# Loads of the mixed image issued one at a time, in an 8-core two-layer spectral network

### What does this kernel compute?

```python
p_attn = jax.nn.softmax(scores, axis=-1)
av = jnp.einsum('bnts,bnsk->bntk', p_attn, vf)
av = av.reshape(B, nh, T, H, W).transpose(0, 2, 1, 3, 4).reshape(B * T, nh, H, W)
p = _fno_layer(av, Pcw, Psw, H, W)          # spectral path + skip path over all pixels
a = _inorm(p + xa, attn_w, attn_b)
an = _inorm(a, norm2_w, norm2_b)
m = _fno_layer(an, m0cw, m0sw, H, W, inner_norm=True, act=True)
m = _fno_layer(m, m1cw, m1sw, H, W, inner_norm=True, act=False)
out = _inorm(m, mon_w, mon_b) + a
```

### Which lines change?

Each of the four loads of the mixed image, from the second on, is issued only when the one before it has landed. The size, the pieces and the order of the loads are as before, and so is the wait of their reader.

```diff
                 for k in range(2):
                     sp.wait_ge(pix_saved[k], 16 * QUADS // 2)
                 for w in range(4):
+                    if w >= 1:
+                        sp.wait_ge(pix_in, 16 * w)
                     sp.dma_start(gn.rearrange("w (t y) -> w t y", y=N)[w::4], mix_d[:, :, :, :, w, :].rearrange("i h j t y -> (i h j) t y")).then_inc(pix_in, 16)
```

### What did one profiled run look like?

How to read it: one execution, slowest core, us unless ns; L and a number is a source line. 1 busy time by engine, 2 the same in 40 slices (tenths; PEclk the granted TensorE clock), 3 DMA queues, 4 the chain that set the end, 5 groups by cost and what they waited for, 6 DMA issues and landing times. The chain is left out here.

```text
span 448.2 us, 11050 instructions; the slowest of 8 cores (438.5 to 448.2 us)
## 1 busy us (share of the span) xinstructions
PE 346.7 (77%) x4670; PEld 214.1 (48%) x4670; DVE 305.8 (68%) x644; ACT 162.0 (36%) x500; POOL 73.8 (16%) x43
## 2 busy tenths in 40 slices
PE   0589766566666568877686898999897978999887
PEld 0564333223333335544343775444564755777653
DVE  2669678635599885666628759952263667997886
ACT  3652111101111111222119416654552231656764
POOL 1000000000000009990076000006500000200003
PEclk9988678758888888899989888875787785888799
DMA  8999999999999999999910210651127000000004
GB/s 233 323 339 330 339 344 344 329 336 334 339 341 339 340 342 330 334 338 328 314 57 1 95 48 3 147 93 48 53 93 187 7 1 0 3 0 1 0 25 165
DMA packets 22273, 85.43 MB, mean 191 GB/s; under 512 B 1680, under 2 KB 10000, under 8 KB 13904
## 3 DMA queue, kind: packets, MB, share of 16 engines
q1 hardware_dynamic: 21136, 80.18, 54.6%
q10 hardware_dynamic: 1088, 4.54, 3.0%
HBM read 78.43 MB, written 6.29 MB: 189 GB/s over the span
## 5 line engine op out<-in xcount | busy, mean ns | idle before, releaser
L485 PE MATMUL banks<-bulk 128*32 128x256 f32 x1040 | 82.8, 442 | 59.4 <-ACT bulk L556 36.2
L292 POOL TENSOR_TENSOR bulk<-coef,cst 128x1024 f32<-128x1024 f32 x33 | 64.7, 1994 | 253.9 <-DVE coef L726 165.4
L556 ACT COPY bulk<-banks 64x128 f32<-64x128 f32 x130 | 35.1, 270 | 150.1 <-PE banks L466 149.3
L619 DVE TENSOR_TENSOR twin<-banks,cst 128x512 f32<-128x512 f32 x65 | 45.0, 692 | 56.9 <-PE banks L485 55.7
L485 PEld LDWEIGHTS banks<-bulk 128*32 128x32 f32 x1040 | 34.2, 120 | 90.3 <-ACT bulk L556 51.4
L622 DVE TENSOR_REDUCE mixed<-twin 128x64 f32<-128x512 f32 x65 | 67.5, 1039 | 2.2
L466 PE MATMUL banks<-cst,bulk 128*64 128x128 f32 x520 | 49.6, 321 | 1.0 <-DVE bulk L346 1.0
L466 PEld LDWEIGHTS banks<-cst,bulk 128*64 128x64 f32 x520 | 31.7, 154 | 33.0 <-issue 28.4
L822 PE MATMUL banks<-bulk 32*32 32x256 f32 x1056 | 36.3, 480 | 6.3 <-issue 4.4
L829 ACT COPY bulk<-banks 128x512 f32<-128x512 f32 x46 | 25.5, 587 | 27.9 <-PE banks L822 27.8
L829 DVE COPY bulk<-banks 128x512 f32<-128x512 f32 x20 | 13.8, 691 | 18.8 <-PE banks L822 18.8
(11 more groups left out here) (335 smaller groups left out, 506.7 us busy)
## 6 DMA issues: line engine op xcount, KB each, us to landing
bulk<-in_w SPq DMA_DIRECT2D x64, 1024.0 KB, 14.3
xs<-in_x SPq DMA_DIRECT2D x4, 512.0 KB, 8.3
g_d<-mixed ACTq DMA_DIRECT2D x4, 512.0 KB, 3.2
mixed<-g_d SPq DMA_DIRECT2D x4, 512.0 KB, 9.5
mix_d<-twin SPq DMA_DIRECT2D x8, 256.0 KB, 2.1
mixed<-mix_d SPq DMA_DIRECT2D x4, 512.0 KB, 8.5
out<-bulk SPq DMA_DIRECT2D x8, 256.0 KB, 2.1
bulk<-in_weights ACTq DMA_DIRECT2D x1, 1120.0 KB, 12.4
```

What stands on the lines that cost most here:

```text
L292: return nc.gpsimd.tensor_tensor(table_of(f).rearrange("p (m k) -> p m k", k=KQ), coef[:, f * 2 * NH:(f + 1) * 2 * NH].unsqueeze(2).broadc ...
L485: last = nc.tensor.matmul(bank[32 * q:32 * q + 32, b * KY * T:(b + 1) * KY * T], operands[:, at:at + 4 * KY], weights_of(j)[:, k * KY * T: ...
L556: last = nc.scalar.copy(x_tiles[rows, j % XTILES, :, f, :], spec_bank(j)[rows, 0:2 * PAIRS].rearrange("p (m a) -> p m a", a=2))
L619: tt(t.rearrange("p (s k o) -> p s k o", s=SETS, k=KY), ps[4 + j % 4].rearrange("p (s k o) -> p s k o", s=SETS, k=KY), K("own_ky").unsquee ...
```

### How long did it take before?

| what | us |
|---|---|
| time, median of 3 runs | 440.52 (439.6 to 440.99) |
| span of the profiled execution, slowest core (core 2) | 448.2 |
| spans of its cores 0 to 7 | 443.8, 438.5, 448.2, 441.1, 446.2, 442.3, 444.6, 440.9 |
| PE busy in that span | 346.7 (77%) |
| VectorE busy | 305.8 (68%) |
| ScalarE busy | 162.0 (36%) |
| the four loads of the change, issue to landing, median | 8.5 |

### Faster or slower?

The edit hardly moved the run time (-0.48%).

With one load in flight at a time the kernel takes 437.83 us (median of 20 runs) against 440.06 us (median of 20 runs of the kernel before): a ratio of 0.9952, 95% interval 0.9929 to 0.9975, some 2.1 us faster.

A forecast was written before the change was run, and what follows sets the result against it. TensorE's table and attention products were taken to bound the stage; zero direct cost and 2.5 us of the hole's at most 4.1 us won back took 440.5 us to 438.0 us, range 434.8 to 441.8 us.

The forecast's parts named there:

- The loads are far from their reader, so the added waits cost nothing: Mixed-image loads on SyncE: one at a time, last lands near 366 us, 11 us before VectorE reads; direct cost zero.
- The hole of 3.07 us is a refill held up by the loads: TensorE's wait at 342.82 us, after 22 of 32 equal matmuls, read as an instruction fetch behind four loads' queued pieces.
- With one load in flight the queue in front of the fetch is at most a quarter as long, so most of the hole goes: TensorE's attention stage: spacing the loads shortens the queue before its instruction fetch, removing most of the 3.07 us hole.
- 3.07 plus 1.03 us at best, a little over half of it counted, 2.5 us: Slowest core's TensorE hole plus its slowed attention group, 4.1 us at best; 2.5 us counted, giving 438.0 us.
- The way to the other side: Loads stretched over up to 30 us meet a later TensorE or VectorE fetch: about 3 us more, 443.5 us; slower at 0.12.

### Why was the prediction right, and where it was loose?

**The main cause.** The gain comes from refills of TensorE's instructions that the four loads no longer hold up long enough to stop it. The trace shows a DMA packet for each block of 16 KB of instructions; in the middle of the attention stage an undisturbed one starts 4.4 us after the one before it. With four loads of 512 KB issued within 2.9 us, 1,799 KB are not yet moved at the last issue, and the packet that falls among them starts 6.1 us after the one before it, on one core 7.0 us; TensorE then stands still in the middle of 32 equal matmuls. These holes add up to 7.8 us over the eight cores, and to 1.6 us once each load waits for the landing of the one before. Every one of the 51 holes between 325 and 362 us, over the eight profiles taken, ends 2.2 to 3.2 us after the start of such a packet. Three kernels show that what counts is the burst at this place and nothing else of the change: waits on SyncE that space nothing gave 0.9993 (0.9954 to 1.0031); the unspaced burst moved behind the attention stage gave no hole at all and 0.9888 (0.9837 to 0.9938); with the loads left out the ratio was 0.9949 (0.9915 to 0.9983), no better than the change's 0.9952 (0.9929 to 0.9975). The same loads issued twice gave 32.2 us of holes and 1.0096 (1.0025 to 1.0166). Contention with the stage's other work is not seen: the copies that empty the PSUM banks take 690 ns on VectorE and 588 ns on ScalarE with the burst and without any loads.

**"The loads are far from their reader, so the added waits cost nothing": right.** It was said that one at a time the last would land near 366 us, 11 us before the reader at 377.33 us. On core 2 it landed at about 351 us, before a reader at 364.69 us. The direction held; the term was mis-sized. It took 6.2 us for each landing and 1.3 us for each issue from a trace where loads queue behind each other. Alone, a load lands in 5.0 us and is issued in 0.5 us, and the landing time is counted from the issue: four take some 20 us, not 30.

**"The hole of 3.07 us is a refill held up by the loads": right,** and in the trace of before it could have been read directly. On that core the 30th instruction packet started 10.9 us after the 29th, and the hole ended 2.2 us after its start; core 1, where the same packet came 7.9 us after, has no hole.

**"With one load in flight the queue in front of the fetch is at most a quarter as long, so most of the hole goes": right in the outcome, not by the proportion that it reasoned with.** Left to move at the last issue were 512 KB instead of 1,799 KB, and the holes fell from 7.8 to 1.6 us. But the refill's delay did not fall to a quarter: it starts 5.7 us after the one before instead of 6.1 us, where 4.4 us is undisturbed, so the delay went from 1.7 to 1.3 us. The holes go because TensorE hardly stands still at a delay of 1.3 us (1.6 us over the eight cores), while at 1.7 us, up to 2.6 us on one core, it does. Nor does the refill wait for all that is queued: with four loads back to back it started when 312 to 582 KB of their 2,048 KB had moved, and with one load at a time when 362 to 492 KB of its 512 KB had. Between, the kernels that issued eight loads back to back, of half the pieces' size or of half as many pieces, left 779 and 1,106 KB and refilled after 5.2 and 5.6 us. The order is not by backlog (the spaced loads, with the least, are at 5.7 us), so how exactly the refill's packet takes its turn stays open, a fixed wait for each refill that meets a load included. The page of the Trainium skill "DMA: Bandwidth & Descriptors", section "Queues, rings and completion order", says that each DMA engine goes round between its queues and changes only at the end of a packet. By that rule alone the length of the other queue would not matter; here three kernels with bursts of the same bytes differ by 0.9 us in the refill and by a factor of two in the holes, which no run here explains.

**"3.07 plus 1.03 us at best, a little over half of it counted, 2.5 us": right in size (some 2.1 us were measured), on a shaky ground.** Both figures were read on one core of a profile in which TensorE was granted 0.81. In a profile at 1.00 of the same loads (with waits on SyncE that space nothing) the holes are 0.55 to 1.92 us for a core. The stage of attention products took 46.3 us on the mean of the eight cores with unspaced loads and 44.8 us with spaced ones. Of these 1.5 us the holes are 0.8 us (7.8 less 1.6 us, over eight cores). The rest goes with the clock: behind 325 us, and still inside the stage, six cores with unspaced loads have a stretch of up to 3.4 us at a granted clock of 0.50, the lower level of 1.2 GHz, and one core with spaced ones (2.3 and 0.3 us on the mean of the eight). The forecast had the clock as a consequence of the hole. With the loads issued twice that fits (0.52 in the 4.3 us behind a hole of 4.25 us, 1.00 before it), but at the usual number of loads it is not shown: with the four loads back to back the stretch begins 0.8 us behind a hole on one core and 7 to 13 us behind on the other five, and three cores of the kernel without any loads, and without holes, also have it. Nor is it time won: counted from 325 us to the end of the kernel, both profiles have 14.3 us at the lower level on the mean of the cores, only later in the changed one, and from VectorE's first read of the image to the end the changed kernel takes 68.0 us instead of 67.4 us. What these two profiles account for is the 0.8 us of holes on the mean core, and 1.2 us between the longest of each (1.92 and 0.69 us for a core); that the timed gain came out at 2.1 us (1.1 to 3.1 us), close to the 2.5 us forecast, is in part luck. That the hole would be smaller in the timed runs because they lie 7.7 us below the profile was a guess. The holes are smaller in the profile at 1.00 than in the one at 0.81; with one profile at 0.81, what made them longer there stays open.

**The way to the other side** was a later refill of TensorE meeting a load while the old hole stays. The old hole went, so this did not happen. Stretched over 18 us the loads do meet two or three more refills, and small holes stand behind the later ones (0.41 us on core 3, 0.40 us on core 0), each under 0.5 us. When the stretch was long and the backlog deep, with the same loads issued twice, it did go that way (48.9 us for the stage instead of 46.4 us).

### What carries over to other kernels?

A wait of TensorE in the middle of a run of equal matmuls, with no releaser, while a burst of small-piece loads is in flight, is to be checked against the packets of the instruction queue: if the wait ends 2 to 3 us behind the start of such a packet and the packet is late against its neighbours' rhythm, the burst costs TensorE time although nobody waits for its data. When the loads have slack, space them, or move them to a stretch where TensorE needs few refills (here 28 to 32 us passed between two of them behind the attention stage); both gave back here, within the intervals, all that leaving the loads out gave. A duration read in one profile is compared only with one at the same granted clock, and many cores show at once what a single slowest core hides.

### What did the runs show of the hardware?

- An issue takes longer while earlier loads are unfinished: one of 1,024 pieces of 512 bytes took SyncE 0.5 us with nothing else in flight and up to 4.6 us as the fourth of a burst; one of 512 pieces took 0.65 us in the median of eight back to back. With the same bytes in eight loads the backlog at the last issue was 779 KB (pieces of half the size) and 1,106 KB (half as many pieces), against 1,799 KB with four.
- Pieces of 256 bytes moved in 18 ns each and pieces of 512 bytes in 27 ns (medians), so half the size costs a third more engine time for the same bytes, not twice as much.
- How late a refill may be before TensorE stands still: a refill that started 1.3 us late on the median core (one load at a time) hardly stopped it, one 2.6 us late (a core with four loads back to back: 7.0 us against 4.4 us) stopped it for 1.92 us, at the granted clock of 1.00.
